# A fused attention and feed-forward layer: the order of the score tiles, and the input added to the output projection by transposes

### What does this kernel compute?

```python
def attn(x):                                   # x: [256, 256] for one core, 16 heads
    q = (x @ Wq.T).reshape(s, 16, 192)          # 128 "nope" and 64 "rope" columns a head
    ckv = x @ Wkva.T                            # 64 compressed columns and 64 rope columns
    kv = rms_norm(ckv[:, :64], norm_weight) @ Wkvb.T      # k_nope and v of 128 each, a head
    # rope on the rope columns of q and k; k_pe is shared by all heads
    scores = q_full @ k_full.T * 192 ** -0.5    # causal mask, softmax in fp32
    return (softmax(scores) @ v).reshape(s, 2048) @ Wo.T

x = layernorm(x + attn(x))
x = layernorm(x + (silu(x @ w_gate.T) * (x @ w_up.T)) @ w_down.T)
```

### What does the change do?

In `scores` the fp32 diagonal tiles of both heads are now issued first, and then the three fp32r products of each head; the semaphore of each head is still raised behind its own last fp32r product. The product of the input with the identity is replaced: the transposed input `xt`, which is in SBUF already, is transposed back into the two banks, in four fp32 transposes of 128x128. They stand right behind the transposes of pair 5, ahead of the scores of pair 7, where the product stood behind `fold_b(6)`. The input in its own layout (`x_res`) is no longer loaded.

```diff
@@ scores
                 for h in range(2):
                     if s >= 1:
                         pe.wait_ge(max_ready[h], s)
                     nc.tensor.matmul(s_ps[h][:, 0:P], q0[:, i, h, :], kt[:, :], start=True, stop=True)
+                for h in range(2):
                     last = three(s_ps[h][:, P:CAUSAL], q1_hi[:, i, h, :], q1_lo[:, i, h, :], kt_hi[:, :], kt_lo[:, :],
                                  True, True)
                     last.then_inc(s_done[h], 1)
@@ new function
+            def input_residual():
+
+                pe.wait_ge(q_lo_ready, NP)
+                for t in range(NT):
+                    for c in range(NC):
+                        nc.tensor.matmul(out_ps[t][:, c * P:(c + 1) * P], xt[:, c, t * P:(t + 1) * P], ident[:, :],
+                                         start=(c == 0), stop=False, is_transpose=True)
@@ loop over pairs
             for s in range(NP):
                 transposes(s)
+                if s == NP - 3:
+                    input_residual()
                 if s + 2 < NP:
                     scores(s + 2)
                 if s + 3 < NP:
@@
                 if s + 1 < NP:
                     fold_b(s + 1)
-                if s == NP - 3:
-                    pe.wait_ge(q_lo_ready, NP)
-                    pe.wait_ge(x_loaded, 16)
-                    for t in range(NT):
-                        residual(out_ps, x_res, t)
                 if s in PROJECTED:
                     project(PROJECTED[s])
                 values(s)
@@ loads
-            sp.dma_start(x_res[:, :, :], x.rearrange("(t p) c -> p t c", p=P)).then_inc(x_loaded, 16)
```

More of the change, by code:

```diff
@@ L51, with layer @@
 WB_O, WB = 2 * LORA, 2 * LORA + 2 * HID
-def layer(nc, x, xt_in, wkva, line_in, wa, wb, wff, out):
+def layer(nc, xt_in, wkva, line_in, wa, wb, wff, out):
     with ExitStack() as ctx:
@@ L83, in layer @@
         ff_hi, ff_lo = (sb(f"ff_{n}", [P, NL + ND, WF], F32R) for n in ("hi", "lo"))
-        x_res = sb("x_res", [P, NT, HID])
         xt = sb("xt", [P, NC, S])
@@ L123, in layer @@
         dn_ps = [o_bank, b_ps]
-        line_loaded, xt_loaded, wkva_loaded, x_loaded = (sem(f"{n}_loaded") for n in ("line", "xt", "wkva", "x"))
+        line_loaded, xt_loaded, wkva_loaded = (sem(f"{n}_loaded") for n in ("line", "xt", "wkva"))
         wa_loaded = [sem(f"wa{s}_loaded") for s in range(NP)]
@@ L793 @@
     for b in range(N_CORES):
-        own = {"x": xs[b], "xt": xs[b].reshape(S, NC, P).transpose(2, 1, 0)}
+        own = {"xt": xs[b].reshape(S, NC, P).transpose(2, 1, 0)}
         cores.append({f"{name}_dram": laid(a) for name, a in {**own, **shared}.items()})
```

### What did one profiled run look like?

One profiled execution on the slowest core, in us unless ns is written; L12 is line 12 of the kernel. 1 busy time (PEld: TensorE's weight loads), 2 busy tenths in 40 slices (PEclk: granted clock), 3 DMA queues, 4 the chain that ended last, 5 costly groups with the idle time before them and its releaser, 6 DMA issues.

```text
span 88.5 us, 1853 instructions; the slowest of 8 cores (86.0 to 88.5 us)
## 1 busy us (share of the span) xinstructions
PE 82.5 (93%) x642; PEld 74.4 (84%) x642; DVE 52.9 (60%) x188; ACT 44.5 (50%) x147; POOL 33.8 (38%) x70
## 2 busy tenths in 40 slices
PE   4999999999999999999999999999989999999910
PEld 4979999997997979989797857789949999999900
DVE  2340093548475967679676977571561798982370
ACT  4400234495959786968779697260031355641000
POOL 5004089034669374390703334000199990000220
PEclk9999999999999999999999999999999999999999
DMA  1999888999753925037040600330000000000003
GB/s 39 198 313 295 283 214 238 294 259 336 242 208 32 377 106 148 0 71 315 7 148 9 228 0 0 100 137 7 0 0 0 0 0 7 0 4 0 0 0 119
DMA packets 4027, 10.47 MB, mean 118 GB/s; under 512 B 433, under 2 KB 1074, under 8 KB 4018
## 3 DMA queue, kind: packets, MB, share of 16 engines
q1 hardware_dynamic: 4016, 10.36, 38.5%
q10 hardware_dynamic: 2, 0.00, 0.0%
HBM read 10.09 MB, written 0.26 MB: 117 GB/s over the span
## 4 chain that ended last, share of the span: by engine, by line
PE 74%; DVE 9%; ACT 8%; issue 3%; POOL 1%; POOLq 1%
PE t_ps L253 7%; ACT prob L454 6%; PE t_ps L298 5%; PE o_ps L313 5%; PE a_ps L262 5%; PE b_ps L323 4%; PE q_ps L246 4%; PE q_ps L247 4%; PE q_ps L248 4%; PE s_ps L287 3%; PE s_ps L421 2%; PE t_ps L421 2%; PE t_ps L426 2%; PE s_ps L426 2%; PE s_ps L422 2%
## 5 line engine op out<-in xcount | busy, mean ns | idle before, releaser
L716 POOL TENSOR_SCALAR prob<-prob,rrow 128x128 f32<-128x128 f32 (+1 forms) x32 | 13.1, 425 | 20.6 <-DVE rrow L563 20.5
L454 ACT ACTIVATE prob<-prob,nmax 128x128 f32<-128x128 f32 (+1 forms) x32 | 14.2, 444 | 4.9 <-DVE nmax L556 4.9
L729 POOL TENSOR_TENSOR rstd<-vareps,mhalf 128x1 f32<-128x1 f32 x4 | 2.2, 549 | 21.6 <-DVE vareps L592 21.6
L253 PE MATMUL t_ps<-warm 128*128 128x256 f32 x42 | 8.5, 379 | 1.2 <-DVE warm L600 1.2
L556 DVE CUSTOM_DVE_ANT_0 prob<-s_ps,mask 128x128 f32<-128x128 f32 (+1 forms) x32 | 9.6, 354 | 0.1
L253 PEld LDWEIGHTS t_ps<-warm 128*128 128x128 f32 x42 | 7.9, 282 | 1.6 <-DVE warm L600 1.2
L246 PE MATMUL q_ps<-xt_hi,a_hi 128*128 128x256 f32 x28 | 8.0, 287 | 0.1
L248 PE MATMUL q_ps<-xt_hi,a_lo 128*128 128x256 f32 x28 | 7.9, 282 | 0.0
L247 PE MATMUL q_ps<-xt_lo,a_hi 128*128 128x256 f32 x28 | 7.9, 282 | 0.0
L262 PE MATMUL a_ps<-wa_raw 128*128 128x64 f32 x56 | 7.1, 269 | 0.0
L262 PEld LDWEIGHTS a_ps<-wa_raw 128*128 128x128 f32 x56 | 7.0, 195 | 0.0
(11 more groups left out here) (146 smaller groups left out, 238.8 us busy)
## 6 DMA issues: line engine op xcount, KB each, us to landing
wa_raw<-wa_dram SPq DMA_DIRECT2D x8, 448.0 KB, 6.4
ff_raw<-wff_dram SPq DMA_DIRECT2D x6, 512.0 KB, 4.4
wb_raw<-wb_dram SPq DMA_DIRECT2D x8, 320.0 KB, 3.5
xt<-xt_dram SPq DMA_DIRECT2D x1, 256.0 KB, 2.5
x_res<-x_dram SPq DMA_DIRECT2D x1, 256.0 KB, 4.0
out_dram<-y SPq DMA_DIRECT2D x2, 128.0 KB, 1.7
wkvat<-wkva_dram SPq DMA_DIRECT2D x1, 128.0 KB, 2.1
line<-line_dram ACTq DMA_DIRECT2D x1, 0.8 KB
```

The lines of the kernel that those rows point to most:

```text
L253: nc.tensor.matmul(ps[:, 0:S], warm[:, 0:P], warm[:, :], start=True, stop=True)
L454: last = nc.scalar.activation(prob[:, i, h, cols], prob[:, i, h, cols], ACT.Exp, bias=nmax[:, i, h, t:t + 1], scale=-1.0, accum_out=rowsum ...
L716: last = nc.gpsimd.tensor_scalar(prob[:, i, h, cols], prob[:, i, h, cols], rrow[:, i, h, t:t + 1], 1.0, ALU.mult, ALU.mult)
```

### How long did it take before?

| what | value |
|---|---|
| time, median of 3 runs | 90.62 us (90.44 to 90.64) |
| time of the profiled execution | 90.33 us |
| its span on the slowest core | 88.5 us (the cores: 86.0 to 88.5) |
| TensorE matmul busy | 82.5 us (93%) |
| VectorE / ScalarE / GpSimd busy | 52.9 / 44.5 / 33.8 us |
| matmul busy from 50 to 60 us | 10.00 of 10 us |
| granted TensorE clock | 1.00 in all stretches of 10 us |
| load of `x_res` | 256 KB, issued at 27.1 us, landed 4.0 us later |

### What was predicted before the run?

TensorE was taken to bound the loop around pair 5, with the chain at the start running through VectorE and ScalarE; +0.19 + 0.08 = +0.27 us on 90.62 gave 90.9 us, range 90.35 to 91.25 us.

### What happened to the run time?

Change in run time: +0.53%.

The changed kernel takes 90.78 us (median of 13 runs, 90.33 to 91.10), the kernel before 90.35 us in the same runs (89.64 to 90.69). The ratio is 1.0053, 95% interval 1.0032 to 1.0074: slower by 0.48 us (0.29 to 0.67). The span of the slowest core is 89.0 us (core 3).

A forecast was written before the change was run, and what follows sets the result against it.

The forecast's parts named there:

- TensorE alone saves about 0.6 us: Pair 5 on TensorE: four transposes, about 0.47 us, replace the product with the identity, 1.06 us, saving some 0.6 us.
- The saving turns into a wait for VectorE: Pair 5: later scores of pair 7 delay VectorE's maxima and the low part behind them; values start +0.19 us later.
- Nothing further is lost behind the values: Behind the values of pair 5: TensorE's work is packed until the projections end, so no further term was added.
- The order of the scores costs 0.08 us at the start: Kernel start: head 0's last product ends 0.22 us later, at 17.27, holding up the chain by about 0.08 us.
- The order costs nothing else: Scores: beyond the 0.22 us delay counted in pair 5 and the 0.08 us at the start, the order got no term.
- The way to the other side: Pair 5: if the low part does not hold up the values, 0.6 us stay saved, 90.1 us; faster had chance 0.27.

### Why was the prediction right, and what it left out?

The forecast was slower by 0.27 us, 90.9 us on 90.62. Measured was 0.48 us (0.29 to 0.67), 90.78 us beside 90.35. The way and the mechanism were right, a saving on TensorE that turns into a wait for VectorE; the size came out 0.21 us too small. The main cause of the outcome: the four transposes, put ahead of the scores of pair 7, and the second diagonal tile, put ahead of head 0's last products, release VectorE's first maximum of pair 7 at 2.18 us after the transposes of pair 5 instead of 1.49. On that maximum hang the low part of pair 4, for which TensorE's values wait, and, through ScalarE's exponentials, the low part of fold 6, for which TensorE's next fold, that of pair 7, waits. Counted from the transposes of pair 5, that fold starts at 5.59 us instead of 5.21. With the two low parts made earlier on VectorE and ScalarE, and TensorE's program untouched, it starts at 4.72 us, and the kernel goes from 0.53% over the kernel before to 0.29% under it. With the transposes put back behind the fold it starts at 5.20 us and the loss falls to 0.13%, not clear of zero (interval -0.03% to 0.28%).

1. **TensorE alone saves about 0.6 us.** Right, and it can be seen once nothing waits. The product with the identity took 1.06 us. The four transposes take 49.97 - 49.50 = 0.47 us, just the pace that was read from the six transposes of a pair. With VectorE's low part moved ahead of the maxima the values start at 2.92 us instead of 3.60, which is 0.68 us: the 0.59 us of the exchange, and some 0.1 us because the fold ahead takes 0.48 us to the next start when the values follow it (51.30 to 51.78 in that kernel), and took 0.58 when the product followed (50.58 to 51.16). The Trainium skill, "Perfetto Trace Analysis", section "Transposes", says to use the transpose and not a standard matmul for a logical transpose; what stood here was a copy by a standard matmul and no transpose, so the runs compare the two ways to the same sum, 0.47 us against 1.06, and not the rule itself. The time of the kernel shows that this price wasn't what counted.

2. **The saving turns into a wait for VectorE.** Right: a wait of 0.78 us for the low part of pair 4 stands ahead of the values, where there was none. The maxima were forecast 0.69 us later and came 0.69 us later (2.18 against 1.49). The term was mis-sized, +0.26 us instead of +0.19 (3.86 against 3.60 us from the transposes of pair 5 to the values): the forecast let TensorE start 0.05 us after the low part ends, and it starts 0.15 us after it (52.50 to 52.65). The low part itself started 1.11 us behind the maxima and not 1.14, which takes 0.03 off that.

3. **Nothing further is lost behind the values.** This step failed. The forecast took the work behind them as packed. But TensorE's next fold had little slack: it waits for the low part of fold 6, which ends at 54.23, and starts at 54.38. In the kernel before that low part ended 0.46 us ahead of the fold; less the 0.15 us of the hand-over that is 0.31 us of slack, and the delay of 0.69 us takes it up and leaves 0.38. That is 0.12 us more than the first wait, so that pair 5 costs +0.38 and not +0.19 us. It is the stronger of the two waits: with the first one removed the values start 0.94 us earlier, the fold not at all, and the ratio is 1.0051.

4. **The order of the scores costs 0.08 us at the start.** Right, and the exact number is in part luck. The first maximum comes 1.06 us after the first score instead of 0.96, and 0.08 us of that arrive at pair 5. The chain runs through VectorE and ScalarE there, so head 0's release 0.22 us later uses up the slack of 0.17 us between 17.05 and 17.22 and goes on. But the forecast's own numbers give 17.27 - 17.22 = 0.05 us, and it doesn't say where its 0.08 comes from. The rest is a hand-over that it left out: in the changed kernel the product ends at 17.37 and the maximum starts at 17.41.

5. **The order costs nothing else.** Nearly right. With the order alone the kernel took 1.0017 times as long, and pair 5 was 0.08 us longer: the low part of the queries of pair 7, on a VectorE whose maxima in pair 4 came 0.22 us later too, now ends just when the scores want it. In the changed kernel this makes 0.03 us: from the transposes of pair 5 the scores of pair 7 start at 1.18 us with the new order and at 1.15 without it.

6. **The way to the other side**, 90.1 us if VectorE's low part didn't hold up the values, named the right condition and only half of it. With just that wait removed the time stayed. With both low parts made earlier the ratio is 0.9971, which is 90.09 us on 90.35. That this is the 90.1 us of the forecast is chance: it meant some 0.5 us under 90.62, and 0.26 us were gained. The next fold still waits 0.19 us there, so the whole saving doesn't come through even then.

The sum of what the rows show is +0.08 us at the start and +0.38 us in pair 5, +0.46 us; 0.48 us were measured. The dropped load of 256 KB shows nowhere: with it dropped or kept, the distance from the first score to pair 5 is the same for the same order of the scores.

The rule in the Trainium skill, "Perfetto Trace Analysis", section "Optimization Strategy", is to find the gaps on the engine that matters and to follow the semaphore back to who updates it. The traces agree for the wait of 0.78 us in the changed kernel, and for that of 1.06 us which appears once the first is removed: each names its low part. But the kernel before has no such gap in pair 5, and in the changed kernel the second wait shows only in the starts. In the kernel before it is the slack of the hand-over, 51.67 to 52.22 for the first and 53.37 to 53.83 for the second, that tells what a delay will do.

### What carries over to other kernels?

Work put ahead of an instruction on the busiest engine delays everything that this instruction releases. Before moving work in a program whose engines hand over in fixed order, list each later instruction that waits on another engine and its slack, for all of the waits: here the slacks were 0.55 and 0.46 us less the 0.15 us of the hand-over, and the new delay was 0.69 us. Removing the first of the two waits that lay behind one another gained nothing here (1.0051 against 1.0053), and what TensorE saves is only worth something once the engines that feed it are moved ahead as well.

### What did the runs show of the hardware?

The order of four fp32 diagonal instructions and six fp32r products in a score block makes no difference to TensorE's own time: from the scores of pair 7 to the next fold it took 1.25 us with the pairs of fp32 instructions apart (49.33 to 50.58), and 1.25 us with the four together (49.97 to 51.22).

A matmul with 64 columns of weights started 0.14 to 0.15 us after the end of the VectorE instruction that it waited for, in the values and the fold of all 8 cores of the changed kernel (on one of them 52.50 to 52.65 and 54.23 to 54.38). The scores, with 128 columns, started 0.06 us after theirs (28.15 to 28.21 in the kernel before). Whether the weights' shape makes that difference wasn't tried.
